# Another order of work around the token turns between two layers of an image kernel

## What was changed

PE multiplies both halves of the tap means after turns 0 and 1, and makes turns 2 and 3 after them. DVE makes the terms of the first half, copies turn 2, makes the terms of the second half and copies turn 3 last. ACT squares tiles 0 and 1, makes the first high part, squares 2 and 3, makes the second high part, and squares the rest as before. The identity products ahead of the tables go from six to two; they stay behind the wait for both token copies of DVE.

```diff
--- before.py
+++ after.py
@@ -765,22 +765,26 @@
             pe.wait_ge(S["xn_ready"], 4)
             pe.wait_ge(S["xn_dve"], 4)
 
-            for n in range(4):
-                if n == 3:
-                    pe.wait_ge(S["feat_act"], 1)
-                turn_back(1, n, "ft_ready")
-
+            def tap_means(half):
+
+                for r in (2 * half, 2 * half + 1):
+                    for ci in range(CH):
+                        rows_of = xn[:, ci, :].rearrange("p (t r c) -> p t r c", r=4, c=COLS)[:, :, r, :]
+                        ins = mm(ps[:, half, :].rearrange("p (t r c) -> p t r c", r=2, c=COLS)[:, :, r % 2, :], tap_sel[:, ci, r, :], rows_of,
+                                 start=(ci == 0), stop=(ci == CH - 1))
+                ins.then_inc(S["mk_ready"], 1)
+
+            turn_back(1, 0, "ft_ready")
+            turn_back(1, 1, "ft_ready")
             pe.wait_ge(S["su_tap_sel"], 1)
-            for r in range(4):
-                for ci in range(CH):
-                    rows_of = xn[:, ci, :].rearrange("p (t r c) -> p t r c", r=4, c=COLS)[:, :, r, :]
-                    ins = mm(ps[:, r // 2, :].rearrange("p (t r c) -> p t r c", r=2, c=COLS)[:, :, r % 2, :], tap_sel[:, ci, r, :], rows_of,
-                             start=(ci == 0), stop=(ci == CH - 1))
-                if r % 2 == 1:
-                    ins.then_inc(S["mk_ready"], 1)
+            tap_means(0)
+            tap_means(1)
+            turn_back(1, 2, "ft_ready")
+            pe.wait_ge(S["feat_act"], 1)
+            turn_back(1, 3, "ft_ready")
             pe.wait_ge(S["feat_act"], 2)
             pe.wait_ge(S["feat_dve"], 2)
-            keep_clock(6)
+            keep_clock(2)
             pe.wait_ge(S["mt_ready"], 2)
 
             def of_tile(i, q):
@@ -1093,7 +1097,7 @@
             norm_mean(1)
             norm_var(1)
             norm_apply(1)
-            for n in (2, 3):
+            def copy_tokens(n):
                 dve.wait_ge(S["ft_ready"], n + 1)
                 V.tensor_copy(feat[:, 2 * n:2 * n + 2, :].rearrange("p t c -> p (t c)"), ps[:, TOK_BANK + n % 3, :]).then_inc(S["feat_dve"], 1)
             dve.wait_ge(S["xn_ready"], 4)
@@ -1107,6 +1111,9 @@
                     to = terms[rng, 0:TILES - off, h * P // 2:(h + 1) * P // 2]
                     last = V.scalar_tensor_tensor(to, hi, term_cols[rng, 2:3], value, ALU.mult, ALU.add)
                 last.then_inc(S["mt_ready"], 1)
+                if h == 0:
+                    copy_tokens(2)
+            copy_tokens(3)
             for n in range(4):
                 ph, hh = divmod(n, 2)
                 V.tensor_copy(part(xn_hi, hh, ph), by_block(xn, hh, ph)).then_inc(S["hi_ready"], 1)
@@ -1325,12 +1332,13 @@
                 else:
                     last = A(hi, value, ACT.Copy)
                 last.then_inc(S["mt_hi"], 1)
-            squares_of([0, 1, 2, 3])
+            squares_of([0, 1])
             act.wait_ge(S["su_term_cols"], 1)
             high_terms(0)
+            squares_of([2, 3])
+            high_terms(1)
             act.wait_ge(S["feat_dve"], 1)
             squares_of([4, 5])
-            high_terms(1)
             act.wait_ge(S["feat_dve"], 2)
             own(squares_of([6, 7]))
             A(n2[:, 1, :], n2[:, 0, :], ACT.Sqrt).then_inc(S["nrm_ready"], 1)
```

## The program it belongs to

```python
x = x + _L0_conv_ref(_gn(x), ...)     # attention in overlapping 8x8 windows
x = x + _L1_conv_ref(_gn(x), ...)     # below
...
norm = feat / jnp.maximum(jnp.linalg.norm(feat, axis=-1, keepdims=True), 1e-12)
A = jnp.einsum('bnc,cc,bcm->bnm', norm, W, jnp.swapaxes(norm, 1, 2)).reshape(b, n, t, nd)
top_A = jnp.argmax(A, axis=-1)
top_feat = local_feat[...]            # for each token the best match in each image row
y = conv over the 32 rows, 7 taps, per channel
ln = (y - mu) * lax.rsqrt(var + LN_EPS) * ln_gamma + ln_beta
out = jnp.mean(jnp.where(ln >= 0, ln, 0.01 * ln), axis=1)
```

## The kernel as it stood

| what | value |
|---|---|
| time, median of 3 | 348.24 us (348.14 to 348.81) |
| the profiled execution | 348.62 us, span 346.8 us on core 2, the slowest (345.7 to 346.8) |
| busy share of the span | PE 91%, DVE 78%, ACT 76%, POOL 70% |
| mean granted TensorE clock of the cores | 0.986 to 1.000 of full speed |
| chain that ended last | PE 46%, ACT 26%, DVE 18% |

### Profiler output for the unedited kernel

How to read it: one execution, slowest core, us unless ns; L and a number is a source line. 1 busy time by engine, 2 the same in 40 slices (tenths; PEclk the granted TensorE clock), 3 DMA queues, 4 the chain that set the end, 5 groups by cost and what they waited for, 6 DMA issues and landing times.

```text
span 346.8 us, 7289 instructions; the slowest of 8 cores (345.7 to 346.8 us)
## 1 busy us (share of the span) xinstructions
PE 314.8 (91%) x2578; PEld 181.3 (52%) x2578; DVE 271.9 (78%) x628; ACT 263.2 (76%) x777; POOL 243.5 (70%) x266
## 2 busy tenths in 40 slices
PE   4998899999999989799999989998999999997864
PEld 3794566666666648694333434444444444353333
DVE  2687896978779655849999789797989888988774
ACT  1247796868668664068644699999999999999992
POOL 6351896658545475949999127878887878787985
PEclk9999999999999999789999999999999999999998
DMA  5451040522304012020000000001000010000000
GB/s 135 140 113 43 4 47 3 89 47 44 58 1 61 3 32 62 0 60 31 2 1 23 0 11 15 16 20 28 15 2 23 16 26 15 24 17 24 15 2 31
DMA packets 9577, 11.25 MB, mean 32 GB/s; under 512 B 1594, under 2 KB 7748, under 8 KB 9540
## 3 DMA queue, kind: packets, MB, share of 16 engines
q1 hardware_dynamic: 8448, 10.17, 13.5%
q10 hardware_dynamic: 1092, 0.61, 0.7%
HBM read 3.69 MB, written 1.06 MB: 14 GB/s over the span
## 4 chain that ended last, share of the span: by engine, by line
PE 46%; ACT 26%; DVE 18%; DMA 4%; issue 3%; POOL 2%; SPq 1%; DVEq 0%
ACT junk L1372 13%; ACT z_ring L1384 8%; PE ps L805 6%; PE ps L490 4%; PE ps L682 4%; PE ps L492 4%; PE ps L491 4%; DVE z_ring L1185 3%; PE ps L618 2%; PE ps L666 2%; PE ps L638 2%; PE ps L801 2%; DMA x_pix<-in_x 2%; PE ps L652 2%; DVE mx L999 2%
## 5 line engine op out<-in xcount | busy, mean ns | idle before, releaser
L1532 POOL TENSOR_TENSOR acc<-z_ring,acc 128x512 f32<-128x512 f32 x69 | 87.9, 1275 | 23.0 <-ACT z_ring L1384 16.6
L1185 DVE SCALAR_TENSOR_TENSOR z_ring<-ps,ssq,rows_bc 128x256 f32<-128x256 f32 x208 | 86.3, 478 | 1.8
L1372 ACT ACTIVATE junk<-ps 128x256 f16<-128x256 f32 x208 | 80.9, 462 | 1.0 <-PE ps L863 0.7
L1384 ACT ACTIVATE z_ring<-z_ring 128x1024 f32<-128x1024 f32 x51 | 58.6, 1155 | 0.0
L1372 ACT ACTIVATION_READ_ACCUMULATOR junk<-ps 128x1 f32 x208 | 57.1, 287 | 0.0
L1465 POOL TENSOR_TENSOR big<-big,rz 128x512 f32<-128x512 f32 (+1 forms) x25 | 25.7, 1026 | 33.0 <-DVE rz L1014 32.6
L860 PE MATMUL ps<-big,ot 128*128 128x512 f16 x104 | 39.5, 380 | 7.1 <-DVE z_ring L1185 7.1
L861 PE MATMUL ps<-big,ot 128*128 128x512 f16 x104 | 39.4, 379 | 0.0
L1268 ACT ACTIVATE big<-ps 64x512 f32<-64x512 f32 x49 | 28.8, 587 | 3.4 <-PE ps L652 3.1
L1522 POOL TENSOR_TENSOR z_ring<-w_taps,feat 128x512 f32<-128x512 f32 x20 | 27.1, 1377 | 5.1 <-ACT feat L1311 5.1
L999 DVE TENSOR_REDUCE mx<-ps 128x8 f32<-128x512 f32 (+1 forms) x25 | 16.8, 671 | 15.7 <-PE ps L618 15.7
(11 more groups left out here) (207 smaller groups left out, 795.5 us busy)
## 6 DMA issues: line engine op xcount, KB each, us to landing
z_ring<-z_ring SPq DMA_DIRECT2D x6, 256.0 KB, 4.1
ot_mix<-ot SPq DMA_DIRECT2D x16, 96.0 KB, 2.1
out<-out_sb SPq DMA_DIRECT2D x8, 128.0 KB, 2.1
feat<-in_w_qkv SPq DMA_DIRECT2D x1, 768.0 KB, 8.7
res_even<-z_ring SPq DMA_DIRECT2D x3, 256.0 KB, 4.0
w_taps<-taps_apart SPq DMA_DIRECT2D x12, 64.0 KB, 3.3
res_odd<-z_ring SPq DMA_DIRECT2D x3, 256.0 KB, 3.9
x_pix<-in_x SPq DMA_DIRECT2D x4, 128.0 KB, 5.4
```

Source lines behind the costliest of these rows:

```text
L1185: last = V.scalar_tensor_tensor(z_ring[:, slot, u, at], ps[:, pair_bank(2 * p + u), at], ssq[:, slot, 2, n:n + 1], rows_bc[:, 0, :], ALU.m ...
L1372: last = A(junk[:, g % 4 * 2 + o, :], ps[:, pair_bank(g), o * C:(o + 1) * C], ACT.Square, accum_out=ssq[:, g // 2 % ZR, 0, n:n + 1])
L1384: A(z, z, ACT.Prelu, alpha=NEG_SLOPE).then_inc(S["l_ready"], 1)
L1532: G.tensor_tensor(acc[:, u, :], *terms, ALU.add).then_inc(S["l_added"], 1)
```

## On the chip

Slower: a run takes 1.4% more time than it did.

| kernel | median | runs | ratio to before, 95% interval |
|---|---|---|---|
| before | 348.34 us | 6 | |
| changed | 353.41 us (351.52 to 355.53) | 6 | 1.0144 (1.011 to 1.0179) |

The change costs 5.1 us. The list of cores of the kernel after (span, mean granted TensorE clock) shows that they no longer agree: before, all eight lay within 345.7 to 346.8 us.

The account below looks back on a forecast made before the run. The prediction took the chain of turns, tap means, second high part and second terms to set the first table: 0.8 us later, plus 0.1 to 0.3 for squares, norms and casts, summed to 0.9, giving 349.1 us, range 348.1 to 350.6.

Parts of the forecast that it names:

- The order of VectorE's pieces: Before the tables: first terms to 155.8 us, copy of turn 2 to 156.45, second terms to 157.2, copy of turn 3 to 157.85.
- the strongest case for a faster kernel: VectorE's four pieces end by 156.8 us on the slowest core, with less TensorE work ahead: 347.9 us; chance of faster 0.10.
- the second terms come earlier: Before the tables: terms there 0.3 us earlier, but TensorE waits for the last copy before its two identity products.
- The delay of the first table: Last copy, then two identity products of 0.50 us: first table at about 158.4 instead of 157.6 us, 0.8 us later.
- A later effect of squares, norms and casts: Last tiles' squares, inverse norms and VectorE's casts hang on the last copy: 0.1 to 0.3 us where the fifth table waits.
- the fall of the clock: TensorE idles some 1.7 us ahead of the first table; a fall to half on the slowest core would cost 1 to 2 us more.
- the step that a later first table moves the end by as much: Behind the first table TensorE is busy 27.85 of 28 us, so any delay there reaches the end in full.

## Afterwards

### Why the prediction was wrong

The direction was right, the size was not: 0.9 us were forecast, with 350.6 us as the upper end, and the change costs 5.1 us. The main cause is an idle stretch of TensorE, 2.01 us long, between its last token turn and the two identity products. Behind it the granted clock falls from 2.4 to 1.2 GHz while the tables, which keep TensorE busy throughout, run. With that stretch filled by seven identity products and nothing else changed, the kernel took 349.73 us, a ratio of 1.0029 to the kernel before (348.82 us when timed beside it) instead of 1.0144: about 4.0 us of the 5.1 are the clock, about 1.0 us the later start of the tables.

- **The order of VectorE's pieces, held.** The prediction laid them end to end: first terms, copy, second terms, copy, with the last copy done at 157.85 us on core 2. The trace has it start at 157.09 and end at 157.77, on a core whose token turns began 0.17 us earlier than before. So the strongest case for a faster kernel, all four pieces done by 156.8 us, did not come about. It also held that the second terms come earlier (at 157.18 instead of 157.54 us) and that this gains nothing, since TensorE waits for the last copy.
- **The delay of the first table, right in kind and somewhat too small.** Forecast was 0.8 us. From the first token turn to the first table core 2 took 6.90 us before (150.68 to 157.58) and 8.02 after (150.51 to 158.53), which is 1.12 us more. The prediction left out the 0.15 us from the end of the copy to the start of the products, and gave the products 0.50 us where 0.61 passed until the table. With the idle stretch filled and these two products taken out, the medians differ by 0.53 us, so their place on the path was read rightly.
- **A later effect of squares, norms and casts, right in size.** The prediction gave it 0.1 to 0.3 us, where the fifth table waits for VectorE. On cores 5 and 7, whose clock stayed up, the 26 tables took 36.4 us from first to last start; before, they took 36.2 to 36.3 on all eight cores. TensorE now waits 0.16 us for VectorE, though behind the sixth table and not at the fifth, and no core waited there before. With the idle stretch filled, all eight cores have this wait too. That kernel's 1.0 us over the kernel before has an interval of 0.5 to 1.5 us, which covers the delay and this effect together. The wait in TensorE's timeline, core 5 of the kernel after:

```profile
165.81 0.63 PE L818 MATMUL ps<-ident,res_even 128*128 128x128 f32 x4 [0.16 <-DVE kn_lo L1129]
```

- **The step that failed: the fall of the clock.** The prediction saw 1.7 us of the idle stretch (2.01 measured), but left the fall behind it out of its sum, as a side case worth 1 to 2 us. Both halves of that were wrong. A fall is the normal case when the slowest of eight cores is timed: in the profiled execution six of eight fell, and the slowest core of each of the six runs had a mean clock of 0.974 to 0.981 (0.986 on the slowest core before). And it costs more, because the clock stays down long after the idle stretch is over. Core 2 had a mean clock of 0.88 over the 43 us from 157 to 200, which is 10.3 us at half clock (43 x 0.12 x 2), and its tables took 4.2 us longer (40.4 against 36.2), of which 0.2 are the later effect above. With the 0.95 us of later start (158.53 against 157.58) this is the whole 5.1 us between its spans (351.9 and 346.8), so the step that a later first table moves the end by as much held. The fall was not equally long on all cores: by the same reckoning it lasted under 4 us on cores 0 and 1 (a mean clock of 0.96). What ends it, with TensorE busy throughout, no run shows.

The trace before already held a price. On core 2 TensorE had idle stretches of 0.82 and 1.27 us between 139 and 142 us, and then ran its next work at half clock (kernel before, busy time by stretch; the clock is the third number from the end):

```profile
138.00:142.00 4.00, 1.91 (x16) 1.43 (x15) 4.00 (x3) 0.33 (x1) 4.00 (x3) 1.00 0.03 7
142.00:144.00 2.00, 2.00 (x14) 1.82 (x13) 2.00 (x4) 0.00 (x0) 1.91 (x11) 0.71 0.00 0
144.00:148.00 4.00, 4.00 (x20) 3.86 (x19) 1.71 (x8) 0.00 (x0) 3.49 (x19) 0.50 0.00 0
148.00:150.00 2.00, 2.00 (x12) 2.00 (x12) 1.32 (x5) 1.14 (x3) 0.00 (x0) 0.58 0.00 0
```

Some 7 us at half clock stood there (0.29, 0.50 and 0.42 of 2, 4 and 2 us, doubled), behind about as much idle time, in two pieces. Most of TensorE's instructions in that stretch were filler, so it probably cost little; no run measured that. In front of 36 us of back-to-back tables the same 7 us come to an estimated 3.4 us, above the 1 to 2 us that were given.

Two other explanations were tried and fell. The new order of the other engines and the token transfers is not needed: with the old order everywhere and TensorE held idle for 1.90 us, the kernel took 355.47 us, a ratio of 1.0186, and its slowest core had a clock of 0.50 from 158 to 170 us. The number of identity products does not decide either: the old order with two of them in place of six, idle for 1.03 us, took 348.86 us (ratio 0.9994), while the new order with six, all behind the 2.01 us of idle, took 354.27 us (1.0144).

The Trainium skill, page "TensorE: Matmul & The Clock Gate", section "HAM oscillation — how this bites in real kernels", tells of a kernel in which waits for DMA between bursts of matmuls throttle the clock, and reckons the cost as the throttled time times one minus the ratio of the clocks. By that rule 10.3 us at 1.2 instead of 2.4 GHz would cost an estimated 5.2 us. The trace agrees in kind, with 4.2 us measured on the tables. Not all of their work doubled: in the chain of core 2 a table's identity product went from 1.05 to 2.0 us, but its product with the terms only from 0.32 to 0.53.

### What to carry to other kernels

In this kernel filler products kept the clock where they stood inside the wait (seven of them, 349.73 us); behind the wait they filled nothing and added their own length to the path (0.61 us for two). When a change moves work of TensorE to the front of a wait and leaves the wait where it was, measure the idle stretch that is left on it and what TensorE has to do right behind it, and price a fall at that work's length, on the worst of all cores. A copy or a set of terms that is made earlier gains nothing while TensorE's wait still covers a piece that is made later: here the terms were ready 0.36 us sooner and the first table started 0.95 us later.

### What was unexpected in the hardware

All eight cores of the changed kernel had the same idle stretch, 2.01 or 2.02 us, but two did not fall, and the others had mean clocks of 0.88 to 0.96 over the tables. On core 2 the fall came only at about 159.7 us (a clock of 0.93 from 158 to 160 us), when TensorE had been busy again for 1.8 us; on core 1 it came at about 157.2 us (0.80 from 156 to 158 us), as its identity products began. So one core, or a mean over cores, can hide what the slowest core pays. The Trainium skill, page "TensorE: Matmul & The Clock Gate", says in its section "What's actually happening" that the point of transition varies from run to run. Here it varies from core to core of one execution, which agrees: core 1 is back at 1.00 from 162 us, core 2 only from 170 us, and the cores' spans are 346.7 to 351.9 us. Idle stretches of 1.03 us (old order, two products) and 0.35 us (filled) at the same place left all cores at 1.00 in the profiled executions; between 1.03 and 1.90 us nothing was tried there. Of the two kernels with the new order and the full idle stretch, six cores fell in the profiled execution of one and two in that of the other, and two with the old order and 1.90 us; why some cores fall and others do not stays open.
